# Who issues the second pass's strips, where the first strips land, and how the last group is written

## The diff under test

The strips' places move: slots 0 and 1 of the strips lie in the ring's first eight chunks, slot 2 and two of the three places for turned halves in the space of the flipped panels, the third in the ring. The first two strips are issued once those chunks have been used, the third after the last panel. Quadrants 2 and 3 are issued by GpSimd in place of ScalarE, with semaphores of their own. VectorE turns the first strip (`EARLY` = 2 halves) before it waits for the last panel. The row means move out of the chain ahead of the features to a place behind the third half, with a tensor `rs_f` and a bank of their own. In the last group the last half is turned in two parts, ahead of the output of the group before, and its eight stores are issued by SyncE (3), ScalarE (3) and GpSimd (2).

```diff
@@ -111,16 +112,15 @@
             w = SW if n % SPLITS < 2 else SW // 2
-            at = n % 3 * SLOT
+            at = (0, SLOT, FLIP0 + 2 * HC * GW)[n % 3]
             return big[:, at:at + w * GW // BLK].rearrange("p (b c) -> p b c", c=w)
-        UNIT0 = 3 * SLOT
         def unit_t(h):
-            at = UNIT0 + h % PLACES * HC * GW
+            at = (FLIP0, FLIP0 + HC * GW, 2 * SLOT)[h % PLACES]
             return big[:, at:at + HC * GW].rearrange("p (c r) -> p c r", c=HC)
-        TEMP = UNIT0 + PLACES * HC * GW
+        TEMP = FLIP0 + 2 * HC * GW + SLOT
+        assert 2 * SLOT + HC * GW <= FLIP0 and 2 * HC * GW <= FLIP
         hT = big[:, TEMP:TEMP + 6 * 512].rearrange("p (b n) -> p b n", b=6)
@@ -266,14 +268,20 @@
         def loaded(n):
-            return sum(4 * 16 * (1 if m < 8 * SPLITS else 2) for m in range(n % 3, n + 1, 3))
+            return sum(2 * 16 * (1 if m < 8 * SPLITS else 2) for m in range(n % 3, n + 1, 3))
         def turned_by(n):
             return n // SPLITS * HALVES + (2, 4, 5)[n % SPLITS]
-        STRIP_AFTER = [(ALL - 1, PANELS - 1), (ALL, PANELS - 1), (ALL, PANELS - 1)]
+        STRIP_AFTER = [(ALL - RING + SLOT // CHUNK, 0), (ALL - RING + 2 * SLOT // CHUNK, 0), (ALL, PANELS)]
+        EARLY = 2
+        def turned_by(n):
+            return n // SPLITS * HALVES + (2, 4, 5)[n % SPLITS]
         assert ALL % RING == 0
@@ -299,6 +307,11 @@
         means = per_tile[:, 0:2 * TILES].rearrange("p (c t) -> p c t", c=2)
+        def last_rows(n):
+            R, j, r = GROUPS - 1, n // 2, n % 2
+            return out_rest[2 * (R - 8) + r, j], obuf[BLK * j:BLK * j + BLK, R % 2, 2 * r:2 * r + 2, :]
         block = ctx.enter_context(nc.Block())
@@ -316,15 +329,21 @@
                     sp.wait_ge(flipped, STRIP_AFTER[n][0])
-                    sp.wait_ge(panel_used, 4 * STRIP_AFTER[n][1])
-                    sp.wait_ge(rest_odd, 2 * CB * STRIP_AFTER[n][1])
+                    if STRIP_AFTER[n][1]:
+                        sp.wait_ge(panel_used, 4 * STRIP_AFTER[n][1])
+                        sp.wait_ge(rest_odd, 2 * CB * STRIP_AFTER[n][1])
                 else:
...
                         sp.dma_start(dst, src).then_inc(unit_full[n % 3], 16)
-            for u in range(2):
-                sp.wait_ge(stored[u], 64 * 4 + 128)
+            sp.wait_ge(obuf_ready, GROUPS)
+            for n in range(0, 3):
+                dst, src = last_rows(n)
+                sp.dma_start(dst, src).then_inc(stored_last, 16)
+            sp.wait_ge(stored[0], 64 * 4 + 128)
+            sp.wait_ge(stored[1], 64 * 4 + 32)
+            sp.wait_ge(stored_last, 16 * 6)
         @block.gpsimd
@@ -342,6 +361,21 @@
                     .then_inc(res_ready, 1)
+            def pool_strips(n):
+                for g in range(2, 4):
+                    for dst, src in strips(g, n):
+                        pool.dma_start(dst, src).then_inc(unit_full_pool[n % 3], 16)
+            for n in range(3):
+                pool.wait_ge(shared, STRIP_AFTER[n][0])
+                pool.wait_ge(flipped, STRIP_AFTER[n][0])
+                if STRIP_AFTER[n][1]:
+                    pool.wait_ge(panel_used, 4 * STRIP_AFTER[n][1])
+                    pool.wait_ge(rest_odd, 2 * CB * STRIP_AFTER[n][1])
+                pool_strips(n)
+            pool.wait_ge(unit_t_full, turned_by(0))
+            pool_strips(3)
             for b in POOL_CHUNKS:
@@ -353,17 +387,32 @@
                     .then_inc(x1_ready, 1)
-            for R in range(GROUPS):
+            def store(R):
                 pool.wait_ge(obuf_ready, R + 1)
-                for j in range(4):
-                    if R < 8:
+                if R < 8:
+                    for j in range(4):
                         pool.dma_start(out_main[R // 4, R % 4, j], obuf[BLK * j:BLK * j + BLK, R % 2, :, :])\
                             .then_inc(stored[R % 2], 16)
-                    else:
+                elif R < GROUPS - 1:
+                    for j in range(4):
                         for r in range(2):
...
                                 .then_inc(stored[R % 2], 16)
+                else:
+                    for n in range(6, 8):
+                        dst, src = last_rows(n)
+                        pool.dma_start(dst, src).then_inc(stored[R % 2], 16)
+            for R in range(GROUPS):
+                for v in range(SPLITS):
+                    n = R * SPLITS + v + 3
+                    if 3 < n < UNITS:
+                        pool.wait_ge(unit_t_full, turned_by(n - 3))
+                        pool_strips(n)
+                    if v == 1 and R:
+                        store(R - 1)
+            store(GROUPS - 1)
         @block.tensor
@@ -541,6 +590,8 @@
                     for c in range(HC):
+                        if R == GROUPS - 1 and h == HALVES - 1 and c == HC // 2:
+                            pe.wait_ge(unit_t_full, R * HALVES + h + 2)
                         a = HALF * (c % 2)
@@ -618,12 +669,6 @@
             act.activation(s2[:, :], s1[:, :], ACT.Sqrt).then_inc(hstd_ready, 1)
-            for n in range(3):
-                act.wait_ge(shared, STRIP_AFTER[n][0])
-                act.wait_ge(flipped, STRIP_AFTER[n][0])
-                for g in range(2, 4):
-                    for dst, src in strips(g, n):
-                        act.dma_start(dst, src).then_inc(unit_full[n], 16)
             for b in C1_ORDER:
@@ -634,19 +679,10 @@
             for R in range(GROUPS):
-                for v in range(SPLITS):
-                    n = R * SPLITS + v + 3
-                    if n < UNITS:
-                        act.wait_ge(unit_t_full, turned_by(n - 3))
-                        for g in range(2, 4):
-                            for dst, src in strips(g, n):
-                                act.dma_start(dst, src).then_inc(unit_full[n % 3], 16)
-                    if v == 0:
-                        act.wait_ge(fT_psum, R + 1)
-                        if R >= 2:
-                            act.wait_ge(out_psum, R - 1)
-                        act.copy(fT[:, R % 2, :, :], TT[:, 0:2 * P].rearrange("p (j r) -> p j r", j=2))\
-                            .then_inc(fT_ready, 1)
+                act.wait_ge(fT_psum, R + 1)
+                if R >= 2:
+                    act.wait_ge(out_psum, R - 1)
+                act.copy(fT[:, R % 2, :, :], TT[:, 0:2 * P].rearrange("p (j r) -> p j r", j=2)).then_inc(fT_ready, 1)
                 act.wait_ge(unit_used, (R + 1) * HALVES)
@@ -658,6 +694,10 @@
                     cp.then_inc(nT_ready, 1)
+            act.wait_ge(obuf_ready, GROUPS)
+            for n in range(3, 6):
+                dst, src = last_rows(n)
+                act.dma_start(dst, src).then_inc(stored_last, 16)
         @block.vector
@@ -798,12 +838,29 @@
                     dve.wait_ge(unit_full[n % 3], loaded(n))
+                    dve.wait_ge(unit_full_pool[n % 3], loaded(n))
                 if h >= PLACES:
...
                               .rearrange("p b (c k) -> p b c k", k=BLK)).then_inc(unit_t_full, 1)
+            def turn_quarters(h):
+                n = h // HALVES * SPLITS + h % HALVES // 2
+                dve.wait_ge(unit_full[n % 3], loaded(n))
+                dve.wait_ge(unit_full_pool[n % 3], loaded(n))
+                dve.wait_ge(unit_used, h - PLACES + 1)
+                for c in range(0, HC, HC // 2):
+                    dve.transpose(unit_t(h)[:, c:c + HC // 2, :].rearrange("p c (b k) -> p b c k", k=BLK),
+                                  strip_in(n)[:, :, c * BLK:(c + HC // 2) * BLK]
+                                  .rearrange("p b (c k) -> p b c k", k=BLK)).then_inc(unit_t_full, 1)
+            dve.wait_ge(panel_used, 4 * (PANELS - 1))
+            dve.wait_ge(rest_odd, 2 * CB * (PANELS - 1))
+            for h in range(EARLY):
+                turn_half(h)
             dve.wait_ge(panel_used, 4 * PANELS)
@@ -830,26 +887,26 @@
                         .then_inc(c1_ready, 1)
-            dve.wait_ge(mean_psum, 1)
-            dve.tensor_tensor(x1_mean[:, :], means[:, 0], rs[:, :], ALU.mult).then_inc(dve_chain, 1)
-            dve.tensor_scalar(rdeg[:, :], means[:, 1], 1.0, None, ALU.add).then_inc(dve_chain, 1)
-            chain[0] += 2
-            dve.wait_ge(dve_chain, chain[0])
-            link(dve.reciprocal(rdeg[:, :], rdeg[:, :]))
-            dve.tensor_tensor(x1_mean[:, :], x1_mean[:, :], res_mean[:, :], ALU.add).then_inc(x1_mean_ready, 1)
             for n, b in enumerate(C1_ORDER):
...
             dve.tensor_scalar(s1[:, :], s1[:, :], 1.0 / E, EPS, ALU.mult, ALU.add).then_inc(c1var_ready, 1)
-            dve.wait_ge(x1_mean_ready, 1)
             dve.wait_ge(c1std_ready, 1)
-            inverse()
+            inverse(rs_f)
             for b in range(BANKS):
                 t = tiles(b)
-                dve.scalar_tensor_tensor(f_sb[:, t, :], cen[:, t, :], 0.0, both(rs[:, t], CT), ALU.max,
```

(35 more changed lines are left out.)

## The program it belongs to

```python
def L0(ego, adj, ...):                      # ego: 5120 x 64, adj: 5120 x 5120, float32
    e = ego + par * (diag[:, None] * ego @ W)        # users and items have their own W
    h = adj @ (adj.T @ e)
    return layernorm(h) * gamma + beta + ego

def L1(features, adj, W):
    neigh = (adj @ features) / (adj.sum(axis=1, keepdims=True) + 1.0)
    return concatenate([features, neigh], axis=-1) @ W.T

h = maximum(layernorm(x), 0.0);  x = x + L0(h, adj, ...)
h = maximum(layernorm(x), 0.0);  x = x + L1(h, adj, W)
```

## The kernel as it stood

| | |
|---|---|
| median of 3 runs (lowest, highest) | 730.26 us (729.26, 738.86) |
| profiled execution, its span | 732.05 us, 730.3 us |
| busy share of the span: TensorE, VectorE, ScalarE, GpSimd | 84%, 70%, 15%, 7% |
| mean DMA rate over the span | 294 GB/s |
| `turn_half` (L803): count, busy, mean of one | 50, 219.4 us, 4.424 us |
| idle before `turn_half`, ended by a strip's load | 41.6 us |
| idle before the last step's output on VectorE (L861), ended by TensorE | 23.8 us |

### Its profile

The page is one execution under the profiler, slowest core; times in us unless marked ns, Lnnn a source line. Parts: engine busy times, 40 slices in busy tenths (PEclk is TensorE's granted clock), DMA queues, the critical chain, the costliest instruction groups (busy, mean ns, idle before and its releaser), DMA issues. The chain is left out here.

```text
span 730.3 us, 14925 instructions
## 1 busy us (share of the span) xinstructions
PE 613.1 (84%) x6750; PEld 329.4 (45%) x6750; DVE 513.4 (70%) x325; ACT 107.9 (15%) x371; POOL 50.7 (7%) x73
## 2 busy tenths in 40 slices
PE   0899999999999999999989648767768787777872
PEld 0755666666666666666657612222223232222221
DVE  6998666666666966666643598757887787878761
ACT  3122222222222222222222100000000000000000
POOL 0700000000000000000000220101011010110103
PEclk9999999999999999999999669999889889989998
DMA  8999999999999999899019989999999999999940
GB/s 236 349 349 349 344 342 341 327 316 308 309 299 315 299 293 290 290 290 290 2 34 213 213 175 353 347 354 366 358 373 359 362 374 354 364 360 352 364 141 13
DMA packets 177891, 214.81 MB, mean 294 GB/s; under 512 B 11644, under 2 KB 136356, under 8 KB 177828
## 3 DMA queue, kind: packets, MB, share of 16 engines
q1 hardware_dynamic: 141072, 158.61, 69.0%
q10 hardware_dynamic: 35220, 53.93, 23.7%
q0 software_dynamic: 1536, 1.31, 0.6%
HBM read 211.21 MB, written 1.31 MB: 291 GB/s over the span
## 5 line engine op out<-in xcount | busy, mean ns | idle before, releaser
L747 DVE STREAM_TRANSPOSE big<-big 128x2048 f32<-128x2048 f32 x100 | 221.7, 2278 | 103.7 <-PE H L428 103.6
L545 PE MATMUL H<-big,e_sb 128*64 128x512 f32 x800 | 207.4, 669 | 81.2 <-DVE big L803 81.2
L803 DVE STREAM_TRANSPOSE big<-big 128x4096 f32<-128x4096 f32 x50 | 219.4, 4424 | 41.6 <-DMA big<-in_adj_dram 41.6
L421 PE MATMUL H<-big,t_sb 32*64 32x512 f32 x2560 | 178.5, 595 | 2.3 <-ACT t_sb L591 2.3
L398 PE MATMUL TT<-big,e_sb 128*64 128x256 f32 x1600 | 176.2, 379 | 0.0
L545 PEld LDWEIGHTS H<-big,e_sb 128*64 128x64 f32 x800 | 61.9, 152 | 211.5 <-issue 144.7
L398 PEld LDWEIGHTS TT<-big,e_sb 128*64 128x64 f32 x1600 | 113.2, 137 | 55.0
L591 ACT COPY t_sb<-TR 32x126 f32<-32x126 f32 x320 | 81.7, 255 | 277.3 <-PE TR L410 273.0
L428 PE MATMUL H<-big,t_sb 32*64 32x256 f32 x1280 | 101.7, 376 | 0.0
L421 PEld LDWEIGHTS H<-big,t_sb 32*64 32x64 f32 x2560 | 91.4, 133 | 20.8 <-issue 9.6
L428 PEld LDWEIGHTS H<-big,t_sb 32*64 32x64 f32 x1280 | 49.5, 132 | 54.1 <-PE H L428 28.3
(11 more groups left out here) (122 smaller groups left out, 189.4 us busy)
## 6 DMA issues: line engine op xcount, KB each, us to landing
big<-in_adj_dram SPq DMA_DIRECT2D x132, 1024.0 KB, 10.5
big<-in_adj_dram ACTq DMA_DIRECT2D x32, 1024.0 KB, 16.9
big<-in_adj_dram SPq DMA_DIRECT2D x32, 512.0 KB, 16.0
big<-in_adj_dram ACTq DMA_DIRECT2D x32, 512.0 KB, 16.9
big<-in_adj_dram SPq DMA_DIRECT2D x8, 256.0 KB, 13.8
big<-in_adj_dram ACTq DMA_DIRECT2D x8, 256.0 KB, 14.6
big<-in_x_dram SPq DMA_DIRECT2D x5, 256.0 KB, 5.9
res<-cen ACTq DMA_DIRECT2D x16, 64.0 KB, 6.0
```

The costliest lines, as they stand in the source:

```text
L421: return pe.matmul(H[r][HALF * a:HALF * a + HALF, :], t_sb[p, i % 2, b, :], main[p, b, a, :, :], start=(i == 0 and b == 0), stop=(i == PAN ...
L545: mm = pe.matmul(H[R % 2][a:a + HALF, :], f_sb[:, column_tile(v, part, c), :], unit_t(R * HALVES + h)[:, c, :], start=(h == 0 and c < 2), ...
L747: dve.transpose(dst.rearrange("p b q k -> p q b k"), natural(s).rearrange("p q (b c) -> p q b c", c=BLK)).then_inc(flipped, 1)
L803: dve.transpose(unit_t(h).rearrange("p c (b k) -> p b c k", k=BLK), strip_in(n)[:, :, part * HC * BLK:(part + 1) * HC * BLK] .rearrange("p ...
```

## Measured

New time over old: 1.0888, so slower.

The changed kernel takes 799.17 us (median of 4 runs, 796.22 to 799.53) against 732.75 us of the kernel before in the same series: a ratio of 1.0888, interval 1.0802 to 1.0973. The profiled execution has a span of 797.1 us.

A forecast was written before the change was run, and what follows sets the result against it. It took ScalarE's issue, holding up the squares between the passes, and then the second pass's loads as the bounds. From 730 us, loads ending 21 earlier and 7 at the end, plus 3 for VectorE, gave 705 us, range 695 to 722.

The forecast's parts named there:

- the rate of the loads: Second pass: loads bound it, at 364 GB/s with full DMA share, while VectorE is busy 40 us in 50.
- strongest way to slower: Second pass: GpSimd's queue out of step with SyncE's, one pair often filled alone; mean 300 GB/s, kernel near 748 us.
- all of slower: Whole kernel: the chance given to the changed kernel being slower, 0.07, beside faster 0.82 and same 0.11.
- The squares off ScalarE's issue: Between the passes: GpSimd issues half of each strip, squares follow the sums; second pass starts near 415, 9.5 us earlier.
- Strips loaded ahead: Before the second pass: 14.7 MB loaded instead of 10.5, worth 11.5 us at 364 GB/s; loads end about 21 us earlier.
- the shorter end: Kernel's end: turning first, in halves, and issuing stores from three queues gives about 7 us.
- a VectorE that nearly fills the pass: Second pass: with less waiting for loads, VectorE's own 48 turns and outputs nearly fill it; priced at 3 us lost.

## Afterwards

### Why the prediction was wrong

I predicted 705 us, with 0.82 for faster; the kernel takes 799.17 us against 732.75.

**The main cause.** The strips' two halves fell out of step. GpSimd's packets carried 4 KB and SyncE's 2 KB, and the DMA engines took them one for one: 101 packets with 0.41 MB against 96 with 0.18 MB in 2 us. A pair of quadrants, partitions 0 to 63 or 64 to 127, took 205 to 223 GB/s wherever one pair was filled at a time: 211 in the changed kernel, 205 with packets of 1 KB, 216 with GpSimd's queue alone, 223 with two queues in the same pair. So GpSimd's pair ran at its limit, SyncE's got half of it, and once GpSimd's half was in, the other pair was filled alone at 211 GB/s. By these figures a strip of 4.19 MB is estimated at 2.10 MB at 205 GB/s, 10.2 us, in which SyncE loads 0.92 MB at 90, and the other 1.18 MB at 211, 5.6 us: 15.8 us, 265 GB/s. From 480 to 680 us, where every third strip is a narrow one of half the size, 266 were measured, and 361 before; the narrow strips are not in the estimate, so that it comes so close is in part luck.

What shows it: with ScalarE issuing the same halves from strip 4 on, and all else of the change kept, the rate was 364 GB/s and the time 713.28 us. With SyncE's and ScalarE's queues, the hardware ones, and packets of 2 KB and 1 KB for the two halves, the loss came back without GpSimd's queue, which is the software one: 285 GB/s, 778.1 us. With these two queues in the same pair of quadrants it was 223 GB/s and 870.18 us. With a queue each for quadrants 0 and 1 against GpSimd's one for quadrants 2 and 3, the rate rose from 266 to 320 GB/s, 755.41 us. Two things stay open: how much of the 44 GB/s that are missing there is GpSimd's queue itself, and whether the pair's limit lies in the partitions written or in the columns of `adj` read, which no run separates; that one queue writing all 128 partitions in the first pass reached 347 GB/s speaks for the partitions.

The Trainium skill, page "SBUF — State Buffer", section "Door 1: The DMA port swizzle", says that bit 6 of the partition number picks one of two halves of the 16 ports and that +32 stays on the same port. By it half of 436 GB/s, 218, is an estimate of a pair's limit; the traces agree within 6%, with 205 to 223. The Trainium skill, page "DMA: Bandwidth & Descriptors", section "SWDGE vs HWDGE vs iDMA", says that a DMA engine takes its queues in turn and that a packet of GpSimd's queue holds preferably up to 4096 bytes; the traces agree, with 101 packets against 96 and 0.41 MB in GpSimd's 101.

**The step that failed: the rate of the loads.** The prediction carried 364 GB/s, the rate with SyncE and ScalarE, over to the new pair of queues, which ran at 266. It had the evidence for the pair's limit in hand, 214 GB/s with one queue at work, and read it as a cost of the start only. It named the right danger as its strongest way to slower, GpSimd's queue out of step with SyncE's, but sized it at a mean of 300 GB/s and 748 us (its 300 us of loads from 425 end at 725; for the other 23 us it names no source): it counted the stretches in which one pair is filled alone, and not that the rate with both queues at work falls too, to 299 GB/s, where the slower pair gets half the faster one's bytes. And it gave all of slower 0.07. The packets' sizes of the two kinds of queue were never set side by side.

**The squares off ScalarE's issue, 9.5 us: right, and half given back earlier.** The prediction put VectorE's start on the second pass near 415, 9.5 us earlier; it came at 420.42, 4.3 us earlier. The stretch from the last panel's copies to the first turn after them did shrink by 9.6 us, from 32.0 to 22.4. The copies before, and after:

```profile
392.71 1.29 DVE L811 COPY big<-H 128x512 f32<-128x512 f32 x2 [19.58 <-PE H L428]
```

```profile
398.01 1.29 DVE L868 COPY big<-H 128x512 f32<-128x512 f32 x2 [4.54 <-PE H L477]
```

They came 5.3 us later. Each of the last two panels took 1.9 us longer, with two TensorE idles of 1.55 and 1.06 us put down to issue, while the first strips were loading; the rest is a later start of the whole run. What causes those idles was not tried.

**Strips loaded ahead and the shorter end, 21 and 7 us.** The 21 us are the 9.5 above and 11.5 for 4.2 MB more loaded ahead; 3 us were put against both for a VectorE that nearly fills the pass. With the loss of rate taken out (ScalarE issuing its half again from strip 4 on) the rest of the change is worth 21.0 us, 734.25 to 713.28, where the prediction had 25. The 3 us did not show: VectorE was busy 157.69 of the 200 us there, and still waited 36.4 us for loads in all, where it had waited 41.6. The end, from the turns of the last wide strip to the last record, went from 33.1 to 26.4 us in the changed kernel (6.8 us, with 7 predicted) and to 28.8 us with ScalarE. The two turns with which it starts, before and after:

```profile
697.19 8.77 DVE L803 STREAM_TRANSPOSE big<-big 128x4096 f32<-128x4096 f32 x2 [2.84 <-DMA big<-in_adj_dram]
```

```profile
770.75 8.77 DVE L844 STREAM_TRANSPOSE big<-big 128x4096 f32<-128x4096 f32 x2 [3.53 <-DMA big<-in_adj_dram]
```

**The sum.** 90.2 MB at 266 in place of 361 GB/s cost 89 us; 4.2 MB loaded ahead bring 11.6, the first strip that waits for the second pass's turns, issued at 431.65 in place of 433.5, brings 1.9, and the end 6.8: 69 us, against 66.8 between the two spans.

### What to carry to other kernels

When a transfer is divided among queues, compare the packets on both sides before the megabytes: here two queues with as many packets each, 413, moved 0.82 and 0.42 MB, and a buffer is full only when its slower side is. When each queue writes only some partitions, look for a stretch in which one works alone; its rate is the ceiling of that side (here 205 to 223 GB/s), and an imbalance then costs time with the DMA share still full (here 266 in place of 361 GB/s). A full DMA share says that the loads are the limit, not that they run at their best rate: read it beside GB/s.

### What the runs showed of the hardware that I had not expected

- A full DMA share stands for 364 GB/s or for 216: share 1.06 with ScalarE and SyncE in different pairs of quadrants, 1.03 with GpSimd's queue alone in one quadrant after another.
- GpSimd's queue answered late in both stretches looked at. Its first strip was issued at 354.94 us and its first packets are in the stretch from 361 to 362; its third strip, issued at 398.51, in that from 403 to 404: more than 4 us in the second case, more than 6 in the first, while SyncE's queue already ran. Issuing itself took 0.63 us a transfer. The Trainium skill, page "DMA: Bandwidth & Descriptors", section "Latency and other measured facts", has about 1 us to the first byte of this queue; these two stretches do not agree, and the measurement decides. What the late answer costs in the second pass was not measured.
